# Another bank for four transposes, a router calculation in two parts, and expert 0's block splits ahead of weight splits

## What was changed

Three things change. The fourth transpose of pair 0 (probabilities of the new keys) is written to `tail` in place of the bank of the second third of the scores. PE's second third of the scores of pair 1 then waits for pair 0's second exponential where it waited for DVE's copy of that transpose, and the wait for the copy moves ahead of pair 1's scores in `tail`. The late router calculation (pairs 1 to 3) is cut in two functions, and `gated(5)` and `gated(6)` stand between them on DVE; on ACT `silu(7)` and `silu(8)` stand ahead of `split_hi(7)`. In steps 12 to 14, ACT has the second `hidden_hi` of a step ahead of `silu`, and DVE has the second `weighted` ahead of `split_lo` and the second `hidden_lo` ahead of `gated`.

```diff
--- before.py
+++ after.py
@@ -98,6 +98,9 @@
         w16T_bank, w32T_bank = tail[0:2 * E, 0:TOK], mb[0:E, 0:TOK]
 
         pt_banks = [ptb[0][:, :], ptb[1][:, :], scores[:, 2 * BANK:3 * BANK], scores[:, BANK:2 * BANK]]
+        def pt_bank(n, j):
+            return tail[:, :] if n == 0 and j == SB else pt_banks[j]
+
         x2T_cols = tail[:, P:P + KD * PT].rearrange("p (k t) -> p k t", k=KD)
 
         xT_banks = [ptb, [scores[:, 2 * BANK:3 * BANK], tail]]
@@ -529,9 +532,9 @@
             silu(5)
             silu(6)
             split_hi(IC + 2)
-            split_hi(IC + 3)
             silu(7)
             silu(8)
+            split_hi(IC + 3)
             router_rows_to_sbuf()
             silu(9)
             weights_to_sbuf(0)
@@ -547,8 +550,8 @@
             for s in range(12, 15):
                 hidden_hi(2 * s - 20)
                 split_hi(s - 2)
+                hidden_hi(2 * s - 19)
                 silu(s)
-                hidden_hi(2 * s - 19)
             hidden_hi(10)
             for s in range(15, LAST):
                 silu(s)
@@ -634,7 +637,7 @@
                 link(dve.tensor_reduce(lg[0:PT, 2:4, :], both, AXX, ALU.add))
                 dve.tensor_reduce(rt[0:PT, 2:4, 0], lg[0:PT, 2:4, :], AXX, ALU.max, negate=True).then_inc(rmax_ready, 1)
 
-            def router_weights(lo, hi):
+            def router_mass(lo, hi):
 
 
 
@@ -656,6 +659,10 @@
                 dve.tensor_tensor(mass[:, :, :, 0, :], higher, pf, ALU.mult)
                 dve.tensor_tensor(pn[0:PT, 0:n, :], p, inverse.broadcast_to([PT, n, E]), ALU.mult)
                 link(dve.tensor_tensor(mass[:, :, :, 1, :], equal, lower, ALU.mult))
+
+            def router_keep(lo, hi):
+                n = hi - lo
+                mass, limit = before[0:PT, 0:n], rt[0:PT, lo:hi, 3:4]
                 link(dve.tensor_reduce(rex[0:PT, 0:n, :], mass.rearrange("q n e a f -> q n e (a f)"), AXX, ALU.add))
                 link(dve.tensor_tensor(keep[0:PT, 0:n, :], rex[0:PT, 0:n, :], limit.broadcast_to([PT, n, E]), ALU.is_le))
                 link(dve.tensor_tensor(rw8[0:PT, lo:hi, :], keep[0:PT, 0:n, :], pn[0:PT, 0:n, :], ALU.mult))
@@ -741,7 +748,8 @@
                     residual(x)
                     layernorm(x1, x, x + 1, xn2_ready)
                 if 0 <= r:
-                    router_weights(r, r + 1)
+                    router_mass(r, r + 1)
+                    router_keep(r, r + 1)
                 if 0 <= o:
                     softmax_sums(o)
                     attention_out(o)
@@ -750,7 +758,7 @@
                     dve.wait_ge(pv_ps, n)
                 dve.tensor_copy(packed_queries(probsT[0:CP, GC * PT:2 * GC * PT]), queries(pt_banks[1][0:CP, :])).then_inc(pt_dve, 1)
                 dve.wait_ge(pt_ps, 4 * n + 4)
-                dve.tensor_copy(packed_queries(probsT[0:PT, CH * PT:(CH + 1) * PT]), queries(pt_banks[SB][0:PT, 0:P])).then_inc(pt_dve, 1)
+                dve.tensor_copy(packed_queries(probsT[0:PT, CH * PT:(CH + 1) * PT]), queries(pt_bank(n, SB)[0:PT, 0:P])).then_inc(pt_dve, 1)
                 if 0 <= x:
                     tokens_lo(x)
                 if 0 <= o:
@@ -803,9 +811,10 @@
             gated(4)
             split_lo(IC)
             split_lo(IC + 1)
-            router_weights(1, 4)
+            router_mass(1, 4)
             gated(5)
             gated(6)
+            router_keep(1, 4)
             gated(7)
             split_lo(IC + 2)
             gated(8)
@@ -827,10 +836,10 @@
                 a = 2 * s - 20
                 weighted(a)
                 hidden_lo(a)
+                weighted(a + 1)
                 split_lo(s - 2)
-                weighted(a + 1)
+                hidden_lo(a + 1)
                 gated(s)
-                hidden_lo(a + 1)
             weighted(10)
             hidden_lo(10)
             for s in range(15, LAST + 1):
@@ -1083,7 +1092,7 @@
                 ring_arrived(pe, 2 * n + 1, j)
                 if n >= 1:
 
-                    pe.wait_ge(*((exp_done, 4 * n - 3), (pt_dve, 2 * n), (pt_act, 2 * n))[j])
+                    pe.wait_ge(*((exp_done, 4 * n - 3), (pt_dve, 2 * n) if n >= 2 else (exp_done, 2), (pt_act, 2 * n))[j])
                 for k in range(KD):
                     for h in range(2):
                         c = (KD * j + k) * SC
@@ -1114,6 +1123,8 @@
                 if 0 <= x:
                     output_projection(x)
                     pe.wait_ge(x2lo_ready, x)
+                if n == 1:
+                    pe.wait_ge(pt_dve, 2)
                 for k in range(KD):
                     for h in range(2):
                         ins = mm(tail[h * HALF:(h + 1) * HALF, 0:SQ], qT[:, k, n * PT + h * SQ:n * PT + h * SQ + HALF],
@@ -1143,7 +1154,7 @@
                         if n == 0 and j == 0:
                             pair_scores(1, 0)
                     else:
-                        transpose(pt_banks[SB][0:PT, 0:USED], probs[0:USED, KV:KV + PT], pt_ps)
+                        transpose(pt_bank(n, SB)[0:PT, 0:USED], probs[0:USED, KV:KV + PT], pt_ps)
                 if 0 <= x:
                     tokens_turned(x)
                 if 0 <= o:
```

## The computation

```python
q, k_new, v_new = ln(x) @ wq.T, ln(x) @ wk.T, ln(x) @ wv.T
k = concat([ctx, k_new], 1); v = concat([ctx, v_new], 1)     # (8, 1556, 256)
x = x + (softmax(q @ k.T / 16) @ v) @ wo.T
h = ln(x).reshape(-1, 256)                                   # (448, 256)
probs = softmax(h @ router_w.T)                              # (448, 8)
w = top_p_weights(probs, 0.9)    # keeps the largest until the sum of those above exceeds 0.9
for e in range(8):
    out += (silu(h @ gate_w[e].T) * (h @ up_w[e].T)) @ down_w[e].T * w[:, e:e + 1]
x = x + out
```

## Baseline

| what | us |
|---|---|
| median of 3 runs (202.3 to 202.58) | 202.52 |
| profiled execution | 202.39 |
| its span | 200.6 |
| PE busy (share of the span) | 195.5 (97%) |
| DVE busy | 135.4 (67%) |
| ACT busy | 93.2 (46%) |
| PE's longest waits: constants at the start, L1090 for DVE L753, L952 for DVE L767 | 1.0, 0.5, 0.4 |
| late router weights on DVE (L651 to L663), from, to | 86.42, 89.65 |
| of these L659 (the sum over the masses) starts at | 88.23 |

### One profiled run, no edit

One profiled execution on the slowest core, in us unless ns is written; L12 is line 12 of the kernel. 1 busy time (PEld: TensorE's weight loads), 2 busy tenths in 40 slices (PEclk: granted clock), 3 DMA queues, 4 the chain that ended last, 5 costly groups with the idle time before them and its releaser, 6 DMA issues.

```text
span 200.6 us, 3346 instructions
## 1 busy us (share of the span) xinstructions
PE 195.5 (97%) x1192; PEld 161.2 (80%) x1192; DVE 135.4 (67%) x302; ACT 93.2 (46%) x195; POOL 4.8 (2%) x14
## 2 busy tenths in 40 slices
PE   8999999999999999999999999999999999999993
PEld 7846847646555769997998999999999999999993
DVE  0586353346448797697787888687887877878743
ACT  2324545406306675485545543644535446354440
POOL 7200000000000000000000000000000000000000
PEclk9999999999999999999999999999999999999999
DMA  6999999999999999500888593059269870000003
GB/s 229 380 415 410 405 402 399 414 406 404 408 409 414 407 412 420 216 0 6 28 227 137 143 213 17 0 206 147 10 243 109 28 30 0 0 3 0 0 3 92
DMA packets 11312, 41.09 MB, mean 205 GB/s; under 512 B 1376, under 2 KB 2592, under 8 KB 11296
## 3 DMA queue, kind: packets, MB, share of 16 engines
q1 hardware_dynamic: 11168, 40.76, 65.6%
q10 hardware_dynamic: 128, 0.11, 0.2%
HBM read 39.03 MB, written 0.46 MB: 197 GB/s over the span
## 4 chain that ended last, share of the span: by engine, by line
PE 93%; DVE 4%; issue 1%; ACT 0%; POOL 0%; DVEq 0%; POOLq 0%
PE scores L952 28%; PE ptb L990 18%; PE ob L1067 10%; PE scores L1090 10%; PE ob L952 8%; PE ptb L852 3%; PE tail L860 2%; PE mb L1053 2%; PE mb L870 1%; PE scores L852 1%; DVE wlo L669 1%; PE ob L1077 1%; PE ob L917 1%; PE tail L852 1%; PE ptb L881 1%; DVE rows L845 1%
## 5 line engine op out<-in xcount | busy, mean ns | idle before, releaser
L496 ACT CAST hhi<-rows 128x448 fp32r<-128x448 f32 (+1 forms) x33 | 18.3, 556 | 49.5 <-DVE rows L778 47.7
L783 DVE TENSOR_TENSOR hlo<-rows,hhi 128x448 fp32r<-128x448 f32 (+1 forms) x33 | 20.1, 611 | 16.9 <-ACT hhi L496 16.4
L952 PE MATMUL scores<-x2hi,whi 128*128 128x448 f32 (+1 forms) x114 | 29.8, 343 | 0.4 <-DVE rows L767 0.4
L952 PE MATMUL scores<-x2lo,whi 128*128 128x448 f32 (+1 forms) x114 | 29.3, 338 | 0.0
L952 PE MATMUL scores<-x2hi,wlo 128*128 128x448 f32 (+1 forms) x114 | 29.2, 337 | 0.0
L669 DVE TENSOR_TENSOR wlo<-ring,whi 128x768 fp32r<-128x768 f32 x28 | 26.7, 958 | 2.5
L409 ACT CAST whi<-ring 128x768 fp32r<-128x768 f32 x28 | 23.1, 830 | 0.0
L1090 PE MATMUL scores<-ring,qT 128*64 128x500 f32 x96 | 21.4, 588 | 0.5 <-DVE probsT L753 0.5
L990 PE MATMUL ptb<-hhi,wlo 128*128 128x448 f32 x60 | 21.8, 363 | 0.0
L952 PEld LDWEIGHTS scores<-x2hi,whi 128*128 128x128 f32 x114 | 20.0, 189 | 2.2 <-issue 1.1
L990 PE MATMUL ptb<-hlo,whi 128*128 128x448 f32 x60 | 21.7, 362 | 0.0
(11 more groups left out here) (212 smaller groups left out, 261.6 us busy)
## 6 DMA issues: line engine op xcount, KB each, us to landing
rows<-ctx_n SPq DMA_DIRECT2D x24, 512.0 KB, 11.3
ring<-ctx_t SPq DMA_DIRECT2D x24, 500.0 KB, 7.5
ring<-wffn SPq DMA_DIRECT2D x14, 768.0 KB, 11.9
rows<-w32T SPq DMA_DIRECT2D x6, 224.0 KB, 11.3
front<-xw SPq DMA_DIRECT2D x1, 768.0 KB, 4.4
first<-wffn SPq DMA_DIRECT2D x1, 768.0 KB, 14.3
first<-wffn SPq DMA_DIRECT2D x2, 384.0 KB, 15.7
wkv<-wproj SPq DMA_DIRECT2D x1, 512.0 KB, 9.9
```

The costliest lines, as they stand in the source:

```text
L496: act.copy(hhi[u % 2][:, t], hid[u % 2][:, t]).then_inc(hhi_done, 1)
L783: dve.tensor_tensor(hlo[u % 2][:, t], hid[u % 2][:, t], hhi[u % 2][:, t].bitcast(F32), ALU.subtract).then_inc(hlo_done, 1)
L952: ins = mm(dst, w[k], xx[:, k, t], start=n == 0, stop=n == 3 * KD - 1)
```

## Timing with the edit

Change in run time: -0.5%.

The changed kernel takes 201.3 us (median of 5, 201.26 to 201.5) where the kernel before takes 202.3 us on the same chip (median of 5, 202.13 to 202.58). The ratio is 0.995, with a 95% interval of 0.9936 to 0.9965: faster by 1.0 us, between 0.7 and 1.3. The profiled execution took 201.26 us, with a span of 199.5 us against 200.6.

A forecast was written before the change was run, and what follows sets the result against it. The prediction took TensorE, busy for 97% of the span, to bound the kernel. Its terms, 0.5 + 0.58 + 0.24 = 1.3 us, came off 202.52 us to give 201.2 us, with a range of 200.8 to 201.8.

The forecast's parts named there:

- The gate of step 9: Late stage: TensorE's 0.42 us wait for the product of step 6, behind the router calculation on VectorE, goes; 0.58 us gained.
- No new wait behind the router: After the products: the rest of the router ends near 90.5, before TensorE transposes its result near 91.4; no new wait.
- The down multiplication of block 5: Its wait for the remainder that ended at 109.27, and its slow start, go with earlier block splits; 0.24 us gained.
- The fourth transpose in another bank: Pair 1's scores no longer stand still 0.46 us for VectorE's copy of the fourth transpose; 0.5 us gained.
- I expect no load to hold back a start that is half a microsecond earlier: DMA queues run near full until 80 us, but loads issued well before use were taken to delay no earlier start.
- The way to a slower kernel: Steps 12 to 14: later products and silu delay the next gate or up 0.63 us per step; 203.1 us; slower 0.03.

## Afterwards

### Why the prediction was right, and where it misread the loads

The forecast was 201.2 us, 1.3 us less than before, as the sum of three pauses of TensorE. The kernel took 201.3 us, 1.0 us less than the kernel before in the same rounds, with a 95% interval of 0.7 to 1.3 us. The main cause is as forecast: TensorE is the bound, and it no longer waits for VectorE at two places of the late stage. From the last context multiplication to the end, the profile before has 126.62 us and the profile after 125.72: 0.90 us of the gain lie there, and they came in every kernel that has these two parts (125.68 to 125.72 us in three profiles).

- **The gate of step 9, forecast 0.58 us: right.** VectorE reached the product of step 6 only behind the whole late router calculation. With the products between two parts of it, the gate starts 1.20 us after the up multiplication ahead of it in place of 1.78. With only this part of the change (VectorE's new order and the two silu ahead of a weight split on ScalarE) the late stage is 0.64 us shorter than before (125.98 against 126.62), and the kernel took 201.77 us against 202.58, ratio 0.9957 (0.9943 to 0.9972). The rest of the 0.64 are the multiplications that came slowly after the pause. The Trainium skill, in "Perfetto Trace Analysis", section "Optimizing Scalar/DVE Operations", says that where ScalarE or VectorE isn't full but makes holes on other engines, breaking up its instructions may let work be complete sooner. The first half is so here, with VectorE busy for 67% of the span and TensorE idle for 0.42 us; what was broken up is a sequence of instructions, and no run here breaks up a single one.
- **No new wait behind the router: right.** The forecast had the rest of the router end near 90.5 us and TensorE want its result near 91.4; they were 90.04 and 91.17.
- **The down multiplication of block 5, forecast 0.24 us: right.** With only the block splits of steps 12 to 14 moved, the late stage is 0.25 us shorter than before (126.37), and the kernel took 202.33 us against 202.58, ratio 0.9982 (0.997 to 0.9994).
- **The fourth transpose in another bank, forecast 0.5 us: right as a pause; what reaches the end depends on the loads.** From pair 1's first scores to the last context multiplication, the two kernels that have the other bank and the usual loads take 49.32 us, and the four that lack it 49.85 to 49.88, so the pause was worth 0.53 us where it stood. With only this part the kernel took 202.21 us against 202.58, ratio 0.9978 (0.9968 to 0.9989). Where pair 1's first scores waited for their load and so started alike, all of it was still there at the end of the stage: with this part alone they started at 24.50 us and the last context multiplication at 73.82, with the router part alone at 24.57 and 74.42, with the splits alone at 24.48 and 74.33. In the two profiles of before and after it is 0.20 us (73.98 against 73.78), as the first scores started 0.34 us later after (24.46 against 24.12).
- **"I expect no load to hold back a start that is half a microsecond earlier": this step failed.** Loads can hold this stage at both ends. At its start, pair 1's first scores wait for a piece of the context. In the profile of after it landed at 24.4 us and TensorE stood still for 1.17 us. In that of before it had landed at 23.4, and TensorE, which itself came 0.9 us later, had no pause. The pause is also there in the kernels with only the router part or only the splits, so the change does not make it, and it lies ahead of the pause that the other bank removes: the 0.34 us are a difference between two executions. With that piece loaded earlier it landed at 21.0 us, the pause was gone and the scores started at 23.59. At the end of the stage, the last piece of context rows landed at 71.3 to 72.4 us in the eight kernels profiled. The kernel with the earlier load was 0.87 us ahead up to 58.54 us, waited for context rows twice (the second time its weight loads stood still for 0.56 us until 72.05), reached the last context multiplication at 73.82, not earlier than the change itself (73.78), and took 201.41 us. The queues move 409 GB/s with a busy share of 1.02 from 46 to 70 us. The forecast saw the full queues on the page and took loads that were issued well ahead of their use for loads with slack, without asking when each piece landed.
- **What that step cost in the whole change: not shown.** In the profile of after no weight load waits for the last rows, so there the loads at the end took nothing of the 0.53 us. The 0.3 us between the forecast gain and the measured one are not clear of noise: the interval reaches to 1.3 us, the forecast counted from 202.52 us where the kernel before took 202.3 in the rounds of the changed kernel, and it took 202.58 and 202.56 in the longer series of the experiments (23 and 17 executions). That the forecast time was off by only 0.1 us is partly luck, as the sum left out both the loads and the start of the program, which differs between executions.
- **The way to a slower kernel, 203.1 us by later products and silu in steps 12 to 14: did not happen.** From step 12 to 196 us in the span TensorE's multiplications start on the beat, 1.20 us for each gate, up or down multiplication.

The Trainium skill, "Perfetto Trace Analysis", section "Matmuls", asks that independent groups rotate through PSUM banks, so that emptying one overlaps the next multiplications. The trace agrees: with the fourth transpose in another bank TensorE went on at 27.45, before VectorE's copy began at 27.56.

Open is the mean of what the other bank gives within the whole change. With the router and the splits changed but the fourth transpose in its old bank the kernel took 201.55 us against 202.56, ratio 0.9953 (0.9939 to 0.9967), while the whole change has 0.995 (0.9936 to 0.9965): the intervals overlap almost wholly.

### What to carry to other kernels

Where one engine is full and a second resource runs full beside it, price a removed pause twice: where it stands, and at the next place where the other resource hands over its last piece. What comes behind that place (here 0.90 us behind the last context load) counted in full; what comes ahead of it counts only as far as the data are there (with one load moved, TensorE was 0.87 us ahead at 58.54 us and had nothing left of it at 73.82). And on an engine that works through one fixed list, look at what stands ahead of the instruction that the bound engine waits for: two short products moved ahead of half a calculation, with two silu moved on ScalarE, were worth 0.6 us and made no new wait.

### What the runs showed of the hardware

- The start of the same program differs between executions by almost a microsecond. The first four multiplications on loaded data (the mean of the query weights) spread over 2.03 us in the profile of before and 1.10 us in that of after, with the same code and a granted clock of 1.00 in both; everything up to the wait for the context moved with them. Up to there a comparison of two single profiles from the start would have put 0.9 us down to the change.
- The first of three loads of 500 KB, issued behind the same loads in all six kernels that keep their order, took 5.7 and 5.9 us to land where it was issued at 17.69 and 17.27 us, and 7.4 to 7.6 us where it was issued at 16.79 to 17.10 us. So the later issue landed a microsecond earlier (at 23.2 to 23.4 us against 24.4 to 24.5). Why is not shown.
- After a pause TensorE's first multiplications come slower: at the gate of step 9 the second two started 0.48 us after the first two (91.24 less 90.76), against 0.41 where the pause was gone, and at block 5 the second started 0.28 us after the first against 0.20. So a pause of 0.42 us cost 0.64 us, and one with no idle time that the waits list cost 0.25 us. The same 0.48 us also stands behind the router's transposes, with no wait listed (92.36 less 91.88 in the kernel after), so a pause is not the only thing that brings it.
- Loads from HBM ran at 409 GB/s over 24 us on this one core. The Trainium skill, "DMA: Bandwidth & Descriptors", section "Where 436 GB/s comes from", gives 435 GB/s for the fabric and about 358 GB/s as the HBM limit per core, the rate of a stack divided by two cores, which it says binds for such loads. This kernel runs on one core, and the measured rate lies above the second figure and below the first.
